# One opening block, contiguous scratch rows, a second preparation inside the maxima-only slots, and later cell outputs in a two-layer gated attention kernel

### What is the reference?

```python
x = x + tanh(g_xattn[0]) * L0_xattn(layernorm(x), ctx)            # 16 heads of 8, all keys
x = x + tanh(g_ffn[0])   * L0_ffn(layernorm(x))                   # "cell": 6 nodes, each an 8-head attention over 100 tokens
x = x + tanh(g_xattn[1]) * L1_xattn(layernorm(x), ctx, ctx, mask) # as layer 0, with a key mask
x = x + tanh(g_ffn[1])   * L1_ffn(layernorm(x))                   # 16-head causal attention, then 8 experts, top 2

def L0_xattn(x1, x2):                     # per entry
    q, k, v = x1 @ wq.T, x2 @ wk.T, x2 @ wv.T      # split in 16 heads
    attn = softmax(q @ k.T * 8 ** -0.5)            # 100 x 1444 per head
    return (attn @ v) @ wo.T + bo
```

### What does the change do?

- The setup block is gone; its work is part of the first cross-attention block. Weights come in four groups, the key weight first, and the tokens, the query weight, the output bias and the gates are issued from ScalarE's queue. The bias is scaled and added to the tokens later.
- The scratch for keys and queries has the order part, row, pair, so that a row's pairs lie side by side; the order of the six products is changed to match. Queries are read back in three transfers in place of six, and written in three in place of one. For the first entry each key part is read as soon as that part is written.
- The second entry's preparation moves from ahead of the first maxima into the slots that hold only maxima (slots 27, 29, ... 43).
- In the cell a unit's output matmuls come one slot later and at the head of the slot, before the products; ScalarE's copy of the summed outputs stays in its slot, behind the early copies.
- GpSimd waits for the second token group before it spreads the keys of that group in the experts' attention.

```diff
-def setup(nc, ctx, A, sh, xs):
...
+class First:
...
+    GROUPS = ((1, 2), (0, 1), (2, 4), (4, 8))
...
+    def turn_weights(self, nc, pe, k, banks):
+        first, end = self.GROUPS[k]
+        pe.wait_ge(self.w_in[k], 16 * (end - first))
+        out = self.place_of(k, banks)
+        for i in range(first, end):
+            mm = nc.tensor.transpose(out[:, i - first, :], self.raw[:, i, :], self.sh.ident[:, :])
+        mm.then_inc(self.w_mm, 1)
...
-PRODUCTS = ((0, 0), (0, 1), (0, 2), (1, 0), (1, 1), (2, 0))
+PRODUCTS = ((0, 0), (1, 0), (2, 0), (0, 1), (1, 1), (0, 2))
 RUNS = ((0, 3), (3, 2), (5, 1))
...
-        self.k_dram = [nc.dram_tensor(f"x_k_dram{r}", [PAIRS, 3, PAIR, SK], BF16).ap() for r in range(3)]
-        self.q_dram = [nc.dram_tensor(f"x_q_dram{r}", [D, 3, 2 * S], BF16).ap() for r in range(3)]
+        self.k_dram = [nc.dram_tensor(f"x_k_dram{r}", [3, PAIR, PAIRS, SK], BF16).ap() for r in range(3)]
+        self.q_dram = [nc.dram_tensor(f"x_q_dram{r}", [3, PAIR, PAIRS, 2 * S], BF16).ap() for r in range(3)]
...
-    def read_k(self, sp, n, pairs, landed):
-
-        for first, length in RUNS:
-            sp.dma_start(self.k_st[n % 3][PAIR * first:PAIR * (first + length), pairs, :],
-                         self.k_dram[n % 3][pairs, 0:length, :, :].rearrange("p a r n -> (a r) p n")).then_inc(landed, 16)
+    def read_k(self, sp, n, pairs, landed, parts=WHOLE_K):
+
+        for part in parts:
+            first, times = RUNS[part]
+            width = (pairs.stop - pairs.start) * SK
+            sp.dma_start(self.k_st[n % 3][PAIR * first:PAIR * (first + times), pairs, :],
+                         self.k_dram[n % 3][part, :, pairs, :].rearrange("r p n -> r (p n)").unsqueeze(0).to_broadcast(
+                             [times, PAIR, width])).then_inc(landed, 16)
...
-        sp.dma_start(self.q_dram[n % 3], self.q_par[:, :, :, :].rearrange("d a t q -> d a (t q)")).then_inc(self.q_written[n % 3], 16)
+        for part in range(3):
+            sp.dma_start(self.q_dram[n % 3][part].rearrange("r p n -> p r n"),
+                         self.q_par[:, part, :, :].rearrange("d t q -> d (t q)")).then_inc(self.q_written[n % 3], 16)
...
-        for j, (part, _) in enumerate(PRODUCTS):
-            sp.dma_start(self.q_st[r][PAIR * j:PAIR * j + PAIR, :, :],
-                         self.q_dram[r][:, part, :].rearrange("(p r) n -> r p n", r=PAIR)).then_inc(self.q_in[r], 16)
+        for first, parts in RUNS:
+            sp.dma_start(self.q_st[r][PAIR * first:PAIR * (first + parts), :, :],
+                         self.q_dram[r][0:parts, :, :, :].rearrange("a r p n -> (a r) (p n)")).then_inc(self.q_in[r], 16)
...
         SPACED = (1, 4, 7, 10, 14, 22, 26, 30, 34)
+        RAMP_SPACED = tuple(HALF + 3 + 2 * m for m in range(PREP))
...
-            return lo <= b and b + 2 < PREPARED
+            return stacks(b)
...
                 def stack_first_k():

-                    xs.write_k(sp, 0, k_parts, (0, 1))
+                    halves = slice(0, PAIRS // 2), slice(PAIRS // 2, PAIRS)
+                    xs.write_k(sp, 0, k_parts, (0,))
                     xs.write_q(sp, 0)
+                    xs.write_k(sp, 0, k_parts, (1,))
+                    xs.await_k_written(sp, 0, (0,))
+                    xs.read_k(sp, 0, halves[0], xs.half_in, (0,))
                     xs.write_k(sp, 0, k_parts, (2,))
                     xs.read_q(sp, 0)
-                    sp.wait_ge(xs.k_written[0], WRITES)
-                    xs.read_k(sp, 0, slice(0, PAIRS // 2), xs.half_in)
-                    xs.read_k(sp, 0, slice(PAIRS // 2, PAIRS), xs.k_in[0])
+                    for part in (1, 2):
+                        xs.await_k_written(sp, 0, (part,))
+                        xs.read_k(sp, 0, halves[0], xs.half_in, (part,))
+                    xs.read_k(sp, 0, halves[1], xs.k_in[0])

                 if layer == 0:
+                    first.load_weights(sp, A, 0)
+                    xs.load_ctx(sp, A, 0)
+                    first.load_weights(sp, A, 2)
+                    first.load_weights(sp, A, 3)
+                    xs.spread_ones(sp)
                     sp.wait_ge(xs.prep_out, 3)
                     xs.load_ctx(sp, A, 1)
                     stack_first_k()
...
                 if layer == 0:
+                    first.load_tokens(act, A)
+                    first.load_weights(act, A, 1)
+                    act.dma_start(bo[:, :], A["L0_xattn_bo"].partition_broadcast(S)).then_inc(bo_in, 16)
+                    first.load_gates(act, A)
...
-    EXP, SUM, TURN, OUT = 0, 1, 2, 2
-    COPY_OUT = UNITS + OUT
+    EXP, SUM, TURN, OUT = 0, 1, 2, 3
+    COPY_OUT = UNITS - 1 + OUT
...
                     if unit_at(t, 0) is not None:
                         scores(t)
+                    if unit_at(t, OUT) is not None:
+                        outputs(t - OUT)
                     for bank, what, m in products(t, EARLY):
                         product(bank, what, m)
                     if unit_at(t, TURN) is not None:
                         transposes(t - TURN)
                     for bank, what, m in products(t, LATE):
                         product(bank, what, m)
-                    if unit_at(t, OUT) is not None:
-                        outputs(t - OUT)
```

More of the change, by code:

```diff
@@ L198, with __init__, sem, load_weights @@
-PRODUCTS = ((0, 0), (0, 1), (0, 2), (1, 0), (1, 1), (2, 0))
+class First:
+    IDENT, HEAD16, ALTERNATE, MADE = 3, 6, 8, 13
+    GROUPS = ((1, 2), (0, 1), (2, 4), (4, 8))
+    def __init__(self, nc, ctx, held, sh):
+        def sem(name):
+            return ctx.enter_context(nc.semaphore(f"first_{name}"))
+        self.sh = sh
+        self.raw = held.enter_context(nc.sbuf_tensor("raw_w", [P, 8, P], F32))
+        self.alternate = held.enter_context(nc.sbuf_tensor("alternate", [P, 2, P // 2], F32))
+        self.g = held.enter_context(nc.sbuf_tensor("g_raw", [P, 4], F32))
+        self.names = ["L0_xattn_wq", "L0_xattn_wk", "L0_xattn_wv", "L0_xattn_wo", "L1_xattn_Wq", "L1_xattn_Wk", "L1_xattn_Wv", "L1_xattn_Wo"]
+        self.w_in = [sem(f"w_in{k}") for k in range(len(self.GROUPS))]
+        self.x_in, self.g_in = sem("x_in"), sem("g_in")
+        self.made, self.sided, self.tanhed = sem("made"), sem("sided"), sem("tanhed")
+        self.w_mm, self.w_out = sem("w_mm"), sem("w_out")
+    def load_weights(self, eng, A, k):
+        for i in range(*self.GROUPS[k]):
+            eng.dma_start(self.raw[:, i, :], A[self.names[i]]).then_inc(self.w_in[k], 16)
+    def load_tokens(self, eng, A):
+        eng.dma_start(self.sh.x[:, :, :], A["x"].rearrange("b s d -> s b d")).then_inc(self.x_in, 16)
+    def load_gates(self, eng, A):
+        for n, name in enumerate(("g_xattn", "g_ffn")):
+            eng.dma_start(self.g[:, 2 * n:2 * n + 2], A[name].partition_broadcast(P)).then_inc(self.g_in, 16)
+    def make(self, nc, pool):
+        sh, k = self.sh, 0
+        def link(ins):
+            nonlocal k
+            k += 1
+            ins.then_inc(self.made, 1)
+            pool.wait_ge(self.made, k)
+        def diagonal(m):
+            link(pool.memset(m[:, :], 0.0))
+            link(pool.affine_select(out=m[:, :], in_=m[:, :], compare_op=ALU.not_equal, fill=1.0, base=0,
+                                    pattern=[[-1, P]], channel_multiplier=1))
+        def of_head(m, heads):
+            size = P // heads
+            link(pool.memset(m[:, :], 1.0))
+            link(pool.affine_select(out=m[:, :], in_=m[:, :], compare_op=ALU.is_ge, fill=0.0, base=0,
+                                    pattern=[[-size, heads]], channel_multiplier=1))
+            link(pool.affine_select(out=m[:, :], in_=m[:, :], compare_op=ALU.is_ge, fill=0.0, base=size - 1,
+                                    pattern=[[size, heads]], channel_multiplier=-1))
+        link(pool.memset(sh.minus_half[:, :], -0.5))
+        diagonal(sh.ident)
+        of_head(sh.head16, 16)
+        link(pool.memset(self.alternate[:, :, :], 0.0))
+        link(pool.affine_select(out=self.alternate[:, :, :], in_=self.alternate[:, :, :], compare_op=ALU.not_equal,
+                                fill=1.0, base=0, pattern=[[-1, 2], [-2, P // 2]], channel_multiplier=1))
+        diagonal(sh.ident_bf)
+        of_head(sh.head8, 8)
+        assert k == self.MADE
+    def sides(self, nc, dve):
+        sh = self.sh
+        dve.wait_ge(self.made, self.HEAD16)
+        nc.vector.tensor_reduce(sh.side[:, :], sh.head16[:, :].rearrange("p (a t) -> p t a", t=2), AX_X, ALU.add
+                                ).then_inc(self.sided, 1)
+        dve.wait_ge(self.made, self.ALTERNATE)
+        nc.vector.tensor_reduce(sh.row_side[:, :], self.alternate[:, :, :], AX_X, ALU.add).then_inc(self.sided, 1)
+        dve.wait_ge(self.sided, 2)
+    def place_of(self, k, banks):
+        first, end = self.GROUPS[k]
+        return banks[k % len(banks)][:, 0:(end - first) * P].rearrange("p (w d) -> p w d", d=P)
+    def turn_weights(self, nc, pe, k, banks):
+        first, end = self.GROUPS[k]
```

(174 more changed lines are left out.)

12 lines of the change are left out of this document (3 added, 9 removed).

### What did one profiled run look like?

One profiled execution on the slowest core, in us unless ns is written; L12 is line 12 of the kernel. 1 busy time (PEld: TensorE's weight loads), 2 busy tenths in 40 slices (PEclk: granted clock), 3 DMA queues, 4 the chain that ended last, 5 costly groups with the idle time before them and its releaser, 6 DMA issues. The chain is left out here.

```text
span 725.6 us, 14423 instructions; the slowest of 8 cores (723.3 to 725.6 us)
## 1 busy us (share of the span) xinstructions
PE 622.0 (86%) x5125; PEld 383.3 (53%) x5125; DVE 465.0 (64%) x1366; ACT 392.5 (54%) x1003; POOL 139.6 (19%) x197
## 2 busy tenths in 40 slices
PE   3669899999998789999973799999999974996996
PEld 2434455555554467666651255555555533663875
DVE  2558778879783477777775877787777707564122
ACT  2322667667677366666650066666666651782431
POOL 1220100101011166666650001010000004400000
PEclk9765899999999899999985589999999995996998
DMA  4397739168484600000002022713900007000000
GB/s 103 105 152 169 127 97 155 39 132 181 112 135 95 99 2 1 1 2 1 1 1 68 5 63 60 141 13 87 141 12 1 3 1 229 4 1 1 1 1 11
DMA packets 32166, 46.36 MB, mean 64 GB/s; under 512 B 11726, under 2 KB 19030, under 8 KB 32096
## 3 DMA queue, kind: packets, MB, share of 16 engines
q1 hardware_dynamic: 31808, 45.45, 30.8%
q10 hardware_dynamic: 288, 0.00, 0.0%
HBM read 34.74 MB, written 10.31 MB: 62 GB/s over the span
## 5 line engine op out<-in xcount | busy, mean ns | idle before, releaser
L849 ACT ACTIVATE x_probs<-x_exp_ps 128x400 f32<-128x400 f32 (+1 forms) x384 | 184.0, 506 | 99.0 <-PE x_exp_ps L720 92.5
L694 PE MATMUL x_max_ps<-x_k_st,x_q_st 96*100 96x512 bf16 (+1 forms) x384 | 158.7, 425 | 20.5 <-DMA x_q_st<-x_q_dram 11.3
L900 DVE CUSTOM_DVE_ANT_0 x_piece_masked<-x_max_ps,x_mask_q 100x512 bf16<-100x512 f32 (+1 forms) x192 | 118.8, 656 | 38.7 <-PE x_max_ps L694 35.3
L720 PE MATMUL x_exp_ps<-x_q_st,x_k_st 102*128 102x200 bf16 (+1 forms) x768 | 131.1, 254 | 7.4 <-ACT x_probs L849 5.4
L903 DVE TENSOR_REDUCE x_max_parts<-x_max_ps 100x1 f32<-100x512 f32 (+1 forms) x192 | 115.8, 652 | 33.2 <-PE x_max_ps L694 30.8
L720 PEld LDWEIGHTS x_exp_ps<-x_q_st,x_k_st 102*128 102x128 bf16 (+1 forms) x768 | 70.5, 101 | 65.9 <-ACT x_probs L849 22.3
L694 PEld LDWEIGHTS x_max_ps<-x_k_st,x_q_st 96*100 96x100 bf16 x384 | 49.9, 130 | 75.8 <-issue 28.1
L734 PE MATMUL x_o_ps<-x_probs,x_v 128*18 128x200 f32 x1536 | 84.6, 338 | 1.5 <-ACT x_probs L849 1.5
L716 PE MATMUL x_exp_ps<-x_mask_k,ident_bf 128*128 128x400 bf16 x192 | 65.5, 341 | 3.7 <-ACT x_probs L849 3.7
L613 POOL TENSOR_TENSOR x_k_parts<-x_k_rest,x_k_parts 128x512 bf16<-128x512 f32 (+1 forms) x24 | 26.8, 1122 | 151.7 <-ACT x_k_parts L834 151.7
L840 ACT ACTIVATE x_q_st<-x_misc,row_side 6x400 bf16<-6x400 f32 x32 | 17.1, 579 | 62.7 <-PE x_misc L702 62.7
(11 more groups left out here) (254 smaller groups left out, 984.0 us busy)
## 6 DMA issues: line engine op xcount, KB each, us to landing
x_k_dram<-x_k_parts SPq DMA_DIRECT2D x24, 361.0 KB
x_k_st<-x_k_dram SPq DMA_DIRECT2D x7, 1083.0 KB, 12.1
x_ctx_raw<-in_ctx SPq DMA_DIRECT2D x8, 704.0 KB
x_k_st<-x_k_dram SPq DMA_DIRECT2D x7, 722.0 KB, 15.8
x_k_st<-x_k_dram SPq DMA_DIRECT2D x9, 361.0 KB, 17.0
x_q_st<-x_q_dram SPq DMA_DIRECT2D x48, 50.0 KB, 2.2
moe_w<-in_L_ffn_w SPq DMA_DIRECT2D x1, 2048.0 KB, 11.0
x_q_dram<-x_q_par SPq DMA_DIRECT2D x8, 150.0 KB, 2.1
```

Of the source, the lines that this page charges most:

```text
L694: nc.tensor.matmul(max_ps[i % 3][0:S, 0:w], q_st[r][0:SPLIT, h // 2, (h % 2) * S:(h % 2) * S + S], k_st[r][0:SPLIT, h // 2, c0:c0 + w], st ...
L720: mm = nc.tensor.matmul(out[:, t * 2 * S:(t + 1) * 2 * S], k_st[r][0:FOLD, pair0 + t, ch * P:ch * P + k], q_st[r][0:FOLD, pair0 + t, :], s ...
L849: nc.scalar.activation(probs[i % (2 * GROUP)][0:k, :], exp_ps[i % 2][0:k, 0:4 * S], ACT.Exp, scale=SCALE).then_inc(xs.exp_out, 1)
L900: nc.vector.tensor_tensor_reduce(piece_masked[:, i % 2, 0:w], piece, mask_q[:, c0:c0 + w], 1.0, LEAST, ALU.add, ALU.max, max_parts[:, h, j ...
```

### What were the times without the change?

| | us |
|---|---|
| time, median of 3 runs (range) | 729.25 (728.99 to 730.02) |
| the profiled execution's own time | 727.11 |
| span of its slowest core (all cores) | 725.6 (723.3 to 725.6) |
| first matmul of the first preparation | 11.96 |
| first maxima matmul | 48.5 |
| first exponential-score matmul | 66.1 |
| cell scores, first and last start | 249.0 and 371.6 |
| first maxima matmul of layer 1 | 394.3 |
| TensorE busy | 622.0 (86% of the span) |
| VectorE busy | 465.0 (64%) |
| ScalarE busy | 392.5 (54%) |

### What was expected?

The prediction took the opening to be bound by a chain of loads and round trips, not an engine. It summed 729.25 - 9 (opening) - 8 (cell) - 1 (queries) = 711 us, 8 times in 10 between 702 and 721.

### What happened to the run time?

Change in run time: +17.1%.

The changed kernel takes 854.42 us, the median of 4 runs (851.97 to 855.05), where the kernel before took 729.25: a ratio of 1.1707 (95% interval 1.1676 to 1.1739). It is 17% slower; the forecast was 711 us. Some executions fall into a slower state, whatever the kernel (755.63 us in one of the four runs of the kernel before), so the times given for the kernel before are medians of its other runs: 729.25 us here and 728.32 beside the first three experiments.

The account below looks back on a forecast made before the run.

Parts of the forecast that it names:

- The opening: Start to first maxima: dropping the block boundary and reading landed key parts saves 14 us, 9 us net.
- the low key parts: Opening: they end at 30.2 us in the kernel before and were expected near 20.
- the first maxima: End of the opening: first maxima matmul at 48.55 us before, expected at 33 to 36.
- slots in which maxima share with the second preparation: Maxima slots, 49 to 63 us: VectorE already back to back, second preparation added; 4 us charged.
- late keys: Second batch's keys may land late after the opening; 1 us charged on average.
- The cell: Cell stage: TensorE waits 10.5 us for ScalarE's copy; one slot of lag removes nearly all, 8 us counted.
- The queries of layer 1: Second layer's queries through scratch, 386.63 to 394.32: three longer reads but three writes save about 1 us.
- The way to the other side: Slots grow 10 us, second keys land 8 us late, cell bound by VectorE: about 733 us; slower 0.04.

Follow-up runs that it names:

- the first three experiments: Changed kernel with one read per copy: 720.38 us; kernel before with new key reads alone: 872.61 us; kernel before with later cell outputs alone: 717.49 us.

### Why was the prediction wrong?

**The main cause: the new reads of the high and the middle key part ran on three of the 16 DMA engines or fewer.** This is the step that failed: the prediction's sum has no term for the key reads, neither at the first entry nor at the seven others, and so took them to cost what the old ones did. They do not: the high key part is read three times over and the middle part twice, each in one transfer with the copies as the outermost dimension. While such reads were all that ran, from 100 to 127 us, every compute engine stood at 0.00 us busy and the DMA share was 0.14, or 0.14 x 16 = 2.2 engines, at 47 GB/s. TensorE waited 147.2 us for keys in six of the eight entries; that is more than the whole loss of 125 us. With the reads mended (one transfer for each copy, 16 rows outermost) and nothing else changed, the share while keys are read was 0.94 and the kernel took 720.38 us in place of 854.42. With these reads, and the scratch order that they need, put alone into the kernel before, it took 872.61 us in place of 728.32. So the reads are enough for the loss, and without them it is gone.

The split is a mechanism that could have been read from the diff. The Trainium skill, page "DMA: Bandwidth & Descriptors", section "Rules for kernel authors", says that an outermost dimension of size c below 16, "e.g. a leading zero-stride broadcast of c copies", confines a transfer to at most c engines. The trace agrees: reads with 3 and 2 copies outermost kept 3.0 engines busy at first (a share of 0.19) and 2.2 on average, and with 16 rows outermost it was 0.94 x 16 = 15. How much such reads cost can be estimated from rows: each copy of a part is 361 KB (a read of 3 copies is 1083 KB), a busy engine here moves 47 / 2.2 = 21 GB/s, and an engine that carries one copy of the high and one of the middle part needs 722 KB / 21 GB/s = 35 us. That is an estimate, as no row names the engine of a copy. The second entry's keys took 45.7 us from issue to the end of the wait, beside another context load.

**The opening: not 9 us gained.** The prediction put the end of the low key parts near 20 us and the first maxima at 33 to 36. The parts came as forecast (GpSimd's last subtraction ended at 20.5), but the first maxima started at 53.6; with the reads mended at 42.7, where the kernel before has 48.5. So the write and read back of the keys was under-sized, at 13 to 16 us, even with the DMA engines full: with the reads mended, the last part's subtraction ended at about 21, the first maxima were 22 us behind it, and the DMA share from 25 to 40 us was 0.96.

**What ate the rest of the opening: the second entry's keys.** The prediction charged 4 us for slots in which maxima share with the second preparation, and 1 us for late keys. With the reads mended the slots took 20.0 us in place of 17.6, so 2.4 us. But the second entry's keys were waited for 10.35 us, in place of 1.69: they were read from 67.2 us on, the kernel before does so at 67.5, and so an earlier start at the first entry only met the same arrival, at 85 to 89 us, sooner. The 1 us for late keys was the term too small, by 8 us. In the end the opening and the first layer lost time even with the reads mended: the first cell score started at 252.2 us in place of 248.4 (medians of the eight cores). That the late preparation is to blame was tested and is wrong: with it put back ahead of the first maxima as well, the kernel took 720.06 us and its cores still waited 8 to 11 us there. Its key writes were queued behind the second entry's queries; but in the kernel before they are issued 13 us earlier, and the reads come no sooner. What would bring these keys earlier stays open. The sum counted time won at the first entry as won for good, without following the next entry's keys.

**The cell: right in mechanism, mis-sized.** The prediction counted 8 of the 10.5 us that TensorE waited for ScalarE's copy, in fear that another engine would limit the shorter slot. None did: the wait fell to 0.7 us and the scores of the cell took 111.2 us in place of 122.9. Alone on the kernel before, this part gave 717.49 us in place of 728.32: 10.8 us.

**The queries of layer 1: 1 us forecast, 0.4 measured.** The way through scratch took 7.25 us in place of 7.7; three reads in place of six saved 1.4 us of issue, and three writes in place of one cost 1.6.

**The experts' attention: no term, and 7 us gained.** The prediction has no term for GpSimd's new wait there. In the kernel before GpSimd spreads keys 16 times in a row; beside that, VectorE needs 7.87 us for two instructions that normalize the second token group (one of them took 7.61 us), and TensorE waits 6.42 us for the result. With the wait GpSimd stops after two, and the same two instructions take 0.93 us. The rows, first of the kernel before, then after the change:

```profile
604.54 7.67 POOL L1782 TENSOR_TENSOR moe_k_bd<-moe_kT,head 128x200 f32<-128x200 f32 x16
604.68 7.87 DVE L1609 TENSOR_SCALAR moe_h<-moe_xi,moe_ln_mv,moe_ln_rstd 100x128 f32<-100x128 f32 x2 [0.89 <-POOL moe_ln_rstd L74]
613.58 0.59 PE L1812 MATMUL moe_J<-ident,moe_h 100*128 100x100 f32 x2 [6.42 <-DVEq L1630]
```

```profile
737.55 0.99 POOL L1852 TENSOR_TENSOR moe_k_bd<-moe_kT,head 128x200 f32<-128x200 f32 x2
737.69 0.93 DVE L1679 TENSOR_SCALAR moe_h<-moe_xi,moe_ln_mv,moe_ln_rstd 100x128 f32<-100x128 f32 x2 [0.89 <-POOL moe_ln_rstd L74]
```

From first to last score matmul this stage takes 45.0 to 45.6 us on every core of the kernel before, of the run with the cell's part alone and of the run with the new key reads alone, none of which has the wait. It takes 38.1 to 39.1 us on 23 of the 24 cores of the three runs that have it (47.2 on the other, at a granted clock of 0.69). The wait alone was not run. So the kernel with its reads mended (720.38 us) holds some 12 us from the cell and, on most cores, 7 from this wait, and the rest of the change cost part of that again: besides the opening, the stretch from the last cell score to the experts' first score grew from 232.8 to 235.3 us (medians of the eight cores), for which no cause was traced.

**The way to the other side** named in the prediction, 733 us by crowded slots, late second keys and a cell bound by VectorE, was not the one that came. Late keys were in it with 8 us, as a matter of when they are prepared; that every entry's reads would be slow was not thought of.

### What carries over to other kernels?

When a diff rewrites a transfer, read its outermost dimension before its row length: here longer contiguous rows were bought with the split over 16 engines, and a DMA share far below 1 while all engines waited was the sign of it in the profile. Repeat a source by separate transfers with the partitions outermost, not by a leading broadcast. And time won at the start of a pipeline counts only up to the next thing that arrives on its own schedule: follow the second entry's data to its landing before counting it.

### What did the runs show of the hardware that was not expected?

- Reads with copies outermost kept 2.2 of 16 DMA engines busy on average (3.0, then 1.0) at 47 GB/s, with nothing else running; the same rows in transfers of 16 rows gave a share of 0.94 at 120 GB/s, beside a context load.
- The rate does not rise with the share: with all 8 cores running, 0.94 x 16 = 15 busy engines of one core moved 120 GB/s, or 8 GB/s each, where 2.2 busy engines moved 21 GB/s each. With the old reads 0.98 x 16 = 16 engines moved 155 GB/s, or 10 each. What limits them was not tested.
- A VectorE instruction on 100x128 float32 took 7.61 us while GpSimd ran 16 multiplications of 7.67 us in all, and 0.56 us at most where GpSimd ran two and then waited.
